# Nine spare products on TensorE in the last round of a recommendation forward pass, and an output copy moved up

## The chip, the cores and the metric

The kernel runs on one core of a Trainium2 chip. The metric is the device time of one execution in microseconds (us). The kernel is written with explicit engine programs: TensorE (PE), VectorE (DVE), ScalarE (ACT), GpSimd (POOL) and SyncE (SP) each run their own list of instructions in order and wait for one another through semaphores.

## The reference

The model takes 2048 samples, each with 13 dense features and 26 table indices:

```python
x = relu(dense @ W0 + b0)                 # 13 -> 512
x = relu(x @ W1 + b1)                     # 512 -> 256
dense_out = relu(x @ W2 + b2)             # 256 -> 64
emb = tables[f, idx[:, f]]                # 26 tables of 12500 x 64
gram = einsum('bid,bjd->bij', emb, emb)   # 26 x 26 for each sample
interact = gram[:, TRIU_I, TRIU_J]        # upper triangle, 325 values
return concatenate([dense_out, interact]) @ Wt + bt   # 389 -> 256
```

All is float32.

## The kernel before

The 2048 samples are cut into 32 units of 64 samples, and four units make a round, so there are 8 rounds (`r` = 0 to 7) of four units (`j` = 0 to 3). `n = 4 r + j` is the number of a unit.

**Gather.** POOL (`gather`, L280) fetches the table rows of a unit with 13 indirect DMAs, each of two fields of 64 samples, into `emb`. The 13 are cut into chunks of 8, 4 and 1 (`CHUNKS`), and each chunk of each `j` has its semaphore `rows_in[j][c]`. For nine of the units the last chunk is fetched by SP instead (`BY_HAND`). The last unit (round 7, `j` = 3, n = 31) isn't one of them: POOL fetches all of its 13 pairs, and the last of them is the last gather of the kernel.

**Transposes.** PE (`transposes`, L539) turns each pair of gathered fields in PSUM (`rowsT_ps`), chunk by chunk. It waits for the chunk's rows. DVE copies the even half and ACT the odd half of each chunk to `embT` (`embT_evac`, L182).

**Gram products.** PE (`gram_products`, L556) forms 16 products of a unit in two halves of 8 into `gram_ps`. It waits for the `embT` copies of the unit, of which DVE's copy of the last chunk is the last. DVE and ACT each copy 8 blocks from each half to `gram` (`gram_evac`, L196) and signal `gram_evac_dve` and `gram_evac_act`.

**Top product.** After each two units, PE (`top(r, q)`, q = 0 or 1) multiplies the 128 samples by the last weight: one product with `h2` (L563), which waits only for the MLP, and seven with `gram` (L569), which wait for all copies of both units. The result stands in the PSUM tile `mlp_ps[q]`. DVE copies it to `out_sb` (`out_evac`, L368), signals `out_ready[q]`, and ACT issues the store (`store`, L444).

**MLP.** The three dense layers of a round (L495, L503, L510) lie between the units on PE, in the same PSUM tiles `mlp_ps[0]` and `mlp_ps[1]`.

**Order on PE in the last round** (`tensor_round(7)`): transposes of unit 0, `top(6, 1)`, gram products of unit 0, transposes of unit 1, MLP, gram products of unit 1, MLP, transposes of unit 2, MLP, gram products of unit 2, and then, written out by hand,

```python
top(r, 0)
transposes(r, 3)
gram_products(r, 3)
# after the last round:
top(ROUNDS - 1, 1)
```

**Order on DVE in the last round** around unit 3: the `embT` copies of the three chunks of unit 3, `out_evac(7, 0)`, the `gram` copies of unit 3, `out_evac(7, 1)`. ACT copies `embT` and `gram` of unit 3 and then issues both stores.

An fp32 product stands in the profile as two MATMUL records: 16 gram products are x32, the seven of L569 are x14, the one with `h2` is x2.

Of the kernel before, what the change touches and what calls it, by code (L numbers as in the profile page):

```python
# [5 lines left out]
def bass_dlrm_forward(  # L6
# [25 lines left out]
    NO = wt.shape[1]  # L32
# [8 lines left out]
    ROUNDS = NU // UR  # L41
# [14 lines left out]
    CHUNKS = [range(0, 8), range(8, 12), range(12, NK)]  # L56
# [4 lines left out]
    BY_HAND = [4, 7, 10, 14, 17, 20, 23, 27, 30]  # L61
    LOADED = 32
    ROW = EMB * 4

    def col(t, g):
        return SQ * t + g - 2
# [11 lines left out]
    with ctx:  # L78
        def sb(name, shape, dt=fp32):
            return ctx.enter_context(nc.sbuf_tensor(name, shape, dt))  # L80

        def pb(name, shape, dt=fp32):
            return ctx.enter_context(nc.psum_tensor(name, shape, dt))

        def sem(name):
            return ctx.enter_context(nc.semaphore(name))

        ident = sb("ident", [P, P])
# [32 lines left out]
        w_gram = sb("w_gram", [P, NS, NO])  # L121
# [9 lines left out]
        mlp_ps = [pb(f"mlp_ps{i}", [P, 512]) for i in range(2)]  # L131
# [35 lines left out]
        out_ready = [sem(f"out_ready_{q}") for q in range(2)]  # L167
# [9 lines left out]
        def rowsT_evac(copy, c, odd, j):  # L177

            ks = CHUNKS[c]
            m = len(ks[odd::2])  # L180
            dst = embT[0:EMB, j % 2, :, 0:F].rearrange("p s (k x) -> p k x s", x=2)
            return copy(dst[:, ks.start + odd:ks.stop:2],  # L182
                        rowsT_ps[BANK[c]][odd * EMB:(odd + 1) * EMB, 0:m])
# [17 lines left out]
        def wait_if_any(eng, semaphore, count):  # L201

            if not isinstance(count, int) or count > 0:
                eng.wait_ge(semaphore, count)
# [4 lines left out]
        def _(sp):  # L210
# [13 lines left out]
            def fetch_rows(i, first, stop):  # L224
                n = BY_HAND[i]
                at = n % 2 * NP + n // 2
                for c0 in range(first, stop, LOADED):
                    _, offs = nc.values_load_multi_w_load_instructions(
                        hand_off[at:at + 1, c0:c0 + LOADED], engines=[sp.engine], min_val=0,
                        max_val=(F * VOCAB - 1) * ROW,  # L230
                        skip_runtime_bounds_check_because="DVE has clamped the rows to their tables")
                    for c, off in enumerate(offs, c0):
                        row = c % 2 * US + c // 2
                        sp.dma_start(by_hand[row:row + 1, i, :].bitcast(mybir.dt.uint8),
                                     tables_bytes[bass.ds(off, ROW)].rearrange("(a e) -> a e", a=1)
                                     ).then_inc(by_hand_in[i], 16)
# [55 lines left out]
        def _(dve):  # L292
# [39 lines left out]
            for x in range(2):  # L332
# [3 lines left out]
            dve.wait_ge(hand_idx_step, 3)  # L336
            nc.vector.tensor_scalar(hand_off[:, :], hand_row[:, :, :].rearrange("n s x -> n (s x)"), float(ROW),
                                    None, ALU.mult).then_inc(hand_idx_ready, 1)
# [8 lines left out]
            def embT_evac(r, j):  # L347

                n = r * UR + j

                wait_if_any(dve, gram_in_psum, (n - 1) * 2)
                for c in range(len(CHUNKS)):
                    dve.wait_ge(rowsT_in_psum[c], n + 1)
                    rowsT_evac(nc.vector.tensor_copy, c, 0, j).then_inc(embT_even[c], 1)

            def gram_blocks(r, j):

                if j % 2 == 0:
                    wait_if_any(dve, top_in_psum[j // 2], r)
                for half in range(2):  # L360
                    dve.wait_ge(gram_in_psum, (r * UR + j) * 2 + half + 1)
                    gram_evac(nc.vector.tensor_copy, DVE_BLOCKS, j, half).then_inc(gram_evac_dve, 1)

            def out_evac(r, q):
                dve.wait_ge(top_in_psum[q], r + 1)

                wait_if_any(dve, stored[q], r * 16)
                nc.vector.tensor_copy(out_sb[:, q, :], mlp_ps[q][:, 0:NO]).then_inc(out_ready[q], 1)  # L368

            def vector_round(r, first=False):  # L370
                for j in range(UR):
                    embT_evac(r, j)

                    if j == 0 and not first:
                        out_evac(r - 1, 1)
                    if j == 3:
                        out_evac(r, 0)
                    gram_blocks(r, j)

            vector_round(0, first=True)
            for r in range(1, ROUNDS):
                vector_round(r)
# [87 lines left out]
        def _(pe):  # L471
# [15 lines left out]
            def mlp_l0(r):  # L487
                for half in range(2):

                    wait_if_any(pe, out_ready[half], r)  # L490

                    nc.tensor.nop(nofuse=True)
                    for m in range(2):
                        c = 2 * half + m
                        last = nc.tensor.matmul(mlp_ps[half][:, m * RS:(m + 1) * RS], w0_sb[:, c * P:(c + 1) * P],  # L495
                                                xT[:, bass.ds(r * 2, 2), :], start=True, stop=True)
                    last.then_inc(l0_in_psum, 1)
# [16 lines left out]
            def transposes(r, j, chunks=range(len(CHUNKS))):  # L514
                n = r * UR + j
                for c in chunks:
                    ks = CHUNKS[c]
                    own = c == LAST and n in BY_HAND

                    if own:  # L520
                        pe.wait_ge(by_hand_in[BY_HAND.index(n)], 16 * P)
                    else:
                        earlier = sum(m in BY_HAND for m in range(j, n, UR)) if c == LAST else 0
                        pe.wait_ge(rows_in[j][c], (r + 1 - earlier) * (16 * len(ks)))

                    if c == LAST:
                        pe.wait_ge(embT_even[0], n + 1)
                        pe.wait_ge(embT_odd[0], n + 1)
                    else:
                        wait_if_any(pe, embT_even[c], n)  # L530
                        wait_if_any(pe, embT_odd[c], n)
                        if c == 0:
                            wait_if_any(pe, embT_even[LAST], n)
                    if len(ks) == 1:

                        nc.tensor.nop(nofuse=True)
                    for k in ks[::2]:
                        m = min(2, ks.stop - k)
                        last = nc.tensor.transpose(rowsT_ps[BANK[c]][0:m * EMB, (k - ks.start) // 2, :, :],  # L539
                                                   by_hand[:, BY_HAND.index(n), :] if own else emb[:, j, k:k + m, :],  # L540
                                                   ident[:, :])
                    last.then_inc(rowsT_in_psum[c], 1)

            def gram_products(r, j):
# [5 lines left out]
                for half in range(2):  # L550
# [6 lines left out]
                                                samples[:, :, 1:F], start=True, stop=True)  # L557
                    last.then_inc(gram_in_psum, 1)

            def top(r, q, slots=range(NS)):  # L560
                if slots.start == 0:
                    pe.wait_ge(h2_ready, r + 1)
                    nc.tensor.matmul(mlp_ps[q][:, 0:NO], h2[:, q * P:(q + 1) * P], wd_sb[:, :],  # L563
                                     start=True, stop=False)

                    pe.wait_ge(gram_evac_dve, (r * UR + 2 * q + 2) * 2)
                    pe.wait_ge(gram_evac_act, (r * UR + 2 * q + 2) * 2)
                for t in slots:
                    last = nc.tensor.matmul(mlp_ps[q][:, 0:NO], gram[:, q, t, :], w_gram[:, t, :],  # L569
                                            start=False, stop=(t == NS - 1))  # L570
                if slots.stop == NS:
                    last.then_inc(top_in_psum[q], 1)

            def tensor_round(r, first=False):

                transposes(r, 0)
                if not first:
                    top(r - 1, 1)
                gram_products(r, 0)
                transposes(r, 1)  # L580
                mlp_l0(r)
                gram_products(r, 1)
                mlp_l1(r)
                transposes(r, 2)
                mlp_l2(r)
                gram_products(r, 2)
                if first:

                    pe.wait_ge(w_top_in, 96)
                    pe.wait_ge(tri_zeroed, 1)  # L590

                if r == ROUNDS - 1:
                    top(r, 0)
                    transposes(r, 3)
                else:
                    transposes(r, 3, range(1))
                    top(r, 0, range(0, 3))
                    transposes(r, 3, range(1, 2))
                    top(r, 0, range(3, NS))
                    transposes(r, 3, range(2, 3))  # L600
                gram_products(r, 3)

            tensor_round(0, first=True)
            for r in range(1, ROUNDS):
                tensor_round(r)
            top(ROUNDS - 1, 1)

# [25 lines left out]
```

## Time and profile before

| | |
|---|---|
| time, median of 3 runs | 535.16 us (534.62 to 535.29) |
| time of the profiled execution | 534.57 us |
| its span, first to last instruction | 532.8 us |
| POOL busy | 385.4 us (72%) |
| PE busy | 351.4 us (66%), mean granted clock 0.776 |
| DVE, ACT busy | 206.3 us, 204.2 us |

The span is 1.8 us shorter than the time of the same execution. Times in the views count from the start of the span. The column PEclk is the clock granted to TensorE as a share of full speed: 1.00 is 2.4 GHz and 0.50 is 1.2 GHz, and a number between them is the mean over a stretch in which it changed. A matmul's recorded duration includes its latency, so that consecutive ones overlap in the records; what a run of them takes is read from the merged line of the timeline.

### The profile page before, as it was taken

How to read it: one execution, taken by the hardware profiler on the slowest of the kernel's cores; microseconds unless marked ns; L12 is line 12 of the kernel's file. 1: busy time of each engine (PE TensorE's matmuls, PEld its weight loads, DVE VectorE, ACT ScalarE, POOL GpSimd, SP SyncE). 2: the span in 40 equal slices, each digit the busy share in tenths (PEclk: the TensorE clock that was granted, in tenths of full speed). 3: DMA queues.
4: the chain of work that ended last, by engine and by line, in shares of the span. 5: the costliest groups of instructions: out<-in, count | busy, mean ns of one | idle time of the engine just before them, and what ended most of it. 6: DMA issues, size and time to landing. Idle time of an engine off the chain costs nothing.

```text
span 532.8 us, 8037 instructions
## 1 busy us (share of the span) xinstructions
PE 351.4 (66%) x1744; PEld 288.7 (54%) x1744; DVE 206.3 (39%) x648; ACT 204.2 (38%) x637; POOL 385.4 (72%) x414
## 2 busy tenths in 40 slices
PE   2347775586665863868646957469566586486956
PEld 1236654475454753757535846358555475465745
DVE  5632541443414444325343344143432443432533
ACT  2133541454315443235243443145431453423622
POOL 5777777777777777777777777777777777777740
PEclk9975986888867877759678688576886787875987
DMA  5122412221222222222122211222212212222210
GB/s 105 27 31 50 90 28 38 37 28 28 28 37 39 28 27 28 39 37 30 27 36 30 36 27 29 38 38 28 27 28 38 37 29 28 29 36 37 27 19 20
DMA packets 23182, 18.66 MB, mean 35 GB/s; under 512 B 12775, under 2 KB 16585, under 8 KB 23116
## 3 DMA queue, kind: packets, MB, share of 16 engines
q0 software_dynamic: 13024, 13.36, 18.0%
q1 hardware_dynamic: 6612, 2.52, 2.2%
q10 hardware_dynamic: 3498, 2.26, 1.3%
q8 instruction: 14, 0.23, 0.2%
q14 instruction: 34, 0.28, 0.2%
HBM read 15.20 MB, written 2.10 MB: 32 GB/s over the span
## 4 chain that ended last, share of the span: by engine, by line
POOL 72%; issue 23%; PE 2%; DMA 1%; DVE 0%; ACT 0%; POOLq 0%; ACTq 0%
POOL emb L280 72%; PE gram_ps L556 1%; PE mlp_ps L569 1%; DMA emb<-in_L_rec_tables_dram,row_idx 1%; DMA raw_idx<-n_r_sparse_features_dram 1%; ACT gram L196 0%; POOLq L78 0%; POOLq L275 0%; DVE out_sb L368 0%; PE rowsT_ps L539 0%; DVE embT L182 0%; DVE wrap L308 0%; DVE wrapped L312 0%; DVE row_idx L318 0%; DVE capped L309 0%
## 5 line engine op out<-in xcount | busy, mean ns | idle before, releaser
L280 POOL DMA_INDIRECT emb<-in_L_rec_tables_dram,row_idx x407 | 384.6, 945 | 127.6 <-issue 123.8
L196 ACT COPY gram<-gram_ps 32x48 f32<-32x48 f32 (+1 forms) x512 | 122.8, 240 | 137.1 <-PE gram_ps L556 131.2
L196 DVE COPY gram<-gram_ps 32x48 f32<-32x48 f32 (+1 forms) x512 | 121.7, 238 | 120.0 <-PE gram_ps L556 113.1
L539 PE MATMUL rowsT_ps<-ident,emb 128*128 128x128 f32 (+1 forms) x215 | 52.9, 356 | 165.4 <-DMA emb<-in_L_rec_tables_dram,row_idx 160.7
L556 PEld LDWEIGHTS gram_ps<-embT 128*128 128x128 f32 x1024 | 142.2, 225 | 16.2 <-issue 8.3
L556 PE MATMUL gram_ps<-embT 128*128 128x100 f32 x1024 | 146.3, 309 | 4.1 <-DVE embT L182 4.1
L539 PEld LDWEIGHTS rowsT_ps<-ident,emb 128*128 128x128 f32 (+1 forms) x215 | 28.9, 168 | 188.1 <-DMA emb<-in_L_rec_tables_dram,row_idx 153.3
L182 DVE COPY embT<-rowsT_ps 64x512 f32<-64x512 f32 (+2 forms) x96 | 64.9, 688 | 154.5 <-PE rowsT_ps L539 154.2
L182 ACT COPY embT<-rowsT_ps 64x512 f32<-64x512 f32 x64 | 54.0, 861 | 130.0 <-PE rowsT_ps L539 129.5
L569 PE MATMUL mlp_ps<-w_gram,gram 128*128 128x256 f32 x224 | 77.6, 514 | 1.7 <-ACT gram L196 1.7
L569 PEld LDWEIGHTS mlp_ps<-w_gram,gram 128*128 128x128 f32 x224 | 60.9, 275 | 15.6 <-DVE gram L196 2.1
L495 PE MATMUL mlp_ps<-xT,w_sb 13*128 13x256 f32 x64 | 30.2, 649 | 0.0
L503 PE MATMUL mlp_ps<-h,w_sb 128*128 128x256 f32 x128 | 29.1, 380 | 0.0
L503 PEld LDWEIGHTS mlp_ps<-h,w_sb 128*128 128x128 f32 x128 | 23.7, 190 | 2.9
L426 ACT ACTIVATE h<-mlp_ps,b_sb 128x256 f32<-128x256 f32 x32 | 13.4, 471 | 26.2 <-PE mlp_ps L495 26.2
L495 PEld LDWEIGHTS mlp_ps<-xT,w_sb 13*128 13x128 f32 x64 | 19.9, 326 | 6.5 <-issue 1.9
L368 DVE COPY out_sb<-mlp_ps 128x256 f32<-128x256 f32 x16 | 6.5, 408 | 41.6 <-PE mlp_ps L569 41.6
L563 PE MATMUL mlp_ps<-wd_sb,h 65*128 65x256 f32 x32 | 15.6, 588 | 0.0
L433 ACT ACTIVATE h<-mlp_ps,b_sb 128x256 f32<-128x256 f32 x16 | 6.7, 470 | 11.7 <-PE mlp_ps L503 11.7
L510 PE MATMUL mlp_ps<-h,w_sb 128*64 128x256 f32 x32 | 8.6, 392 | 0.0
L563 PEld LDWEIGHTS mlp_ps<-wd_sb,h 65*128 65x128 f32 x32 | 7.9, 303 | 0.1
L439 ACT ACTIVATE h<-mlp_ps,b_sb 64x256 f32<-64x256 f32 x8 | 3.8, 470 | 10.1 <-PE mlp_ps L510 10.1
(28 smaller groups left out, 33.0 us busy)
## 6 DMA issues: line engine op xcount, KB each, us to landing
by_hand<-in_L_rec_tables_dram SPq DMA_DIRECT2D x1152, 0.2 KB
emb<-in_L_rec_tables_dram,row_idx POOLq DMA_INDIRECT x407, 2.7
out_dram<-out_sb ACTq DMA_DIRECT2D x16, 128.0 KB, 2.1
w_gram<-w_tri SPq DMA_DIRECT2D x3, 192.0 KB
w_sb<-in_L_rec_W_dram SPq DMA_DIRECT2D x1, 512.0 KB
raw_idx<-n_r_sparse_features_dram SPq DMA_DIRECT2D x2, 182.0 KB, 4.0
w_gram<-w_tri SPq DMA_DIRECT2D x1, 224.0 KB
x_sb<-in_r_dense_features_dram ACTq DMA_DIRECT2D x1, 104.0 KB, 2.3
```

Source lines behind the costliest of these rows:

```text
L182: return copy(dst[:, ks.start + odd:ks.stop:2], rowsT_ps[BANK[c]][odd * EMB:(odd + 1) * EMB, 0:m])
L196: last = copy(gram[FP * g:FP * (g + 1), q, t0:NS, c0 + a0 * SQ + s:c0 + a1 * SQ:SQ], gram_ps[FP * s:FP * (s + 1), a0:a1, src:src + SQ * (N ...
L280: nc.gpsimd.indirect_dma_start(emb[:, j, k, :], None, tables_v[:, :], bass.IndirectOffsetOnAxis(ap=row_idx[:, r * UR + j, k:k + 1], axis=0 ...
L426: last = nc.scalar.activation(h0[:, c, :], mlp_ps[half][:, m * RS:(m + 1) * RS], ACT.Relu, bias=b0_sb[:, c:c + 1])
L433: last = nc.scalar.activation(h1[:, m, :], mlp_ps[0][:, m * RS:(m + 1) * RS], ACT.Relu, bias=b1_sb[:, m:m + 1])
L495: last = nc.tensor.matmul(mlp_ps[half][:, m * RS:(m + 1) * RS], w0_sb[:, c * P:(c + 1) * P], xT[:, bass.ds(r * 2, 2), :], start=True, stop ...
L503: last = nc.tensor.matmul(mlp_ps[0][:, m * RS:(m + 1) * RS], w1_sb[:, c, m * P:(m + 1) * P], h0[:, c, :], start=(c == 0), stop=(c == H0 // ...
L510: last = nc.tensor.matmul(mlp_ps[1][0:H2, 0:RS], w2_sb[:, c, :], h1[:, c, :], start=(c == 0), stop=(c == H1 // P - 1))
L539: last = nc.tensor.transpose(rowsT_ps[BANK[c]][0:m * EMB, (k - ks.start) // 2, :, :], by_hand[:, BY_HAND.index(n), :] if own else emb[:, j ...
L556: last = nc.tensor.matmul(gram_ps[:, a, 0:SQ * (F - 1)], samples.rearrange("p s f -> p (s f)"), samples[:, :, 1:F], start=True, stop=True)
L563: nc.tensor.matmul(mlp_ps[q][:, 0:NO], h2[:, q * P:(q + 1) * P], wd_sb[:, :], start=True, stop=False)
L569: last = nc.tensor.matmul(mlp_ps[q][:, 0:NO], gram[:, q, t, :], w_gram[:, t, :], start=False, stop=(t == NS - 1))
```

## The change

Five products of no use are added on PE between the first and the second chunk of the last unit's transposes, and four between its gram products and `top(7, 1)`. Each multiplies the identity by the first 256-column slot of `w_gram`, has the shape of a top product (128 x 128 by 128 x 256, fp32), and writes `mlp_ps[0]`, which nobody reads after `out_evac(7, 0)`. Before each of the two groups PE waits for `out_ready[0]` to reach 8, which is that copy. For it to come in time, DVE makes `out_evac(7, 0)` ahead of the `embT` copies of unit 3, and no longer behind them.

```diff
+    SPARE = [5, 4]
...
             def vector_round(r, first=False):
                 for j in range(UR):
+                    if r == ROUNDS - 1 and j == 3:
+                        out_evac(r, 0)
                     embT_evac(r, j)
 
                     if j == 0 and not first:
                         out_evac(r - 1, 1)
-                    if j == 3:
+                    if r < ROUNDS - 1 and j == 3:
                         out_evac(r, 0)
                     gram_blocks(r, j)
...
+            def spare(n):
+
+                pe.wait_ge(out_ready[0], ROUNDS)
+                for _ in range(n):
+                    nc.tensor.matmul(mlp_ps[0][:, 0:NO], ident[:, :], w_gram[:, 0, :], start=True, stop=True)
...
                 if r == ROUNDS - 1:
                     top(r, 0)
-                    transposes(r, 3)
+                    transposes(r, 3, range(1))
+                    spare(SPARE[0])
+                    transposes(r, 3, range(1, len(CHUNKS)))
                 else:
...
             for r in range(1, ROUNDS):
                 tensor_round(r)
+            spare(SPARE[1])
             top(ROUNDS - 1, 1)
```

## Rows read from the trace of the kernel before

**Rows 1.** The page's chain of work that ended last, by engine.
```profile
POOL 72%; issue 23%; PE 2%; DMA 1%; DVE 0%; ACT 0%; POOLq 0%; ACTq 0%
```

**Rows 2.** The same chain in order of time, 511 to 531 us: start, us, what.
```profile
511.70 0.94 POOL emb L280
512.64 0.30 issue
512.94 2.75 DMA emb<-in_L_rec_tables_dram,row_idx
515.70 0.14 issue
515.83 0.41 PE rowsT_ps L539
516.24 0.02 issue
516.26 0.37 DVE embT L182
516.63 0.04 issue
516.68 6.06 PE gram_ps L556 x32
...
524.50 0.25 ACT gram L196
524.75 0.14 issue
524.89 4.92 PE mlp_ps L569 x14
529.80 0.03 issue
529.83 0.42 DVE out_sb L368
```

**Rows 3.** Timeline of PE, last round: start, us, engine, line, [idle before, releaser].
```profile
501.89 3.81 PE L556 MATMUL gram_ps<-embT 128*128 128x100 f32 x32
505.55 0.62 PE L563 MATMUL mlp_ps<-wd_sb,h 65*128 65x256 f32 x2
506.00 3.19 PE L569 MATMUL mlp_ps<-w_gram,gram 128*128 128x256 f32 x14
509.51 0.66 PE L539 MATMUL rowsT_ps<-ident,emb 128*128 128x128 f32 x4 [0.33 <-DMA emb<-in_L_rec_tables_dram,row_idx]
514.48 0.64 PE L539 MATMUL rowsT_ps<-ident,emb 128*128 128x128 f32 x2 [4.31 <-DMA emb<-in_L_rec_tables_dram,row_idx]
515.83 0.39 PE L539 MATMUL rowsT_ps<-ident,emb 128*64 128x128 f32 x1 [0.71 <-DMA emb<-in_L_rec_tables_dram,row_idx]
516.68 6.05 PE L556 MATMUL gram_ps<-embT 128*128 128x100 f32 x32 [0.46 <-DVE embT L182]
522.57 0.62 PE L563 MATMUL mlp_ps<-wd_sb,h 65*128 65x256 f32 x2
524.89 4.91 PE L569 MATMUL mlp_ps<-w_gram,gram 128*128 128x256 f32 x14 [1.70 <-ACT gram L196]
```

**Rows 4.** Busy time by stretch: stretch, us, busy and (x started), PEclk, DMA.
```profile
502.00:510.00 8.00, 7.67 (x52) 6.84 (x52) 3.82 (x16) 4.33 (x17) 6.17 (x7) 1.00 0.22 28
510.20:514.50 4.30, 0.03 (x1) 0.03 (x1) 1.02 (x1) 1.02 (x1) 2.83 (x3) 1.00 0.17 25
514.60:516.70 2.10, 0.93 (x4) 0.27 (x4) 1.09 (x3) 0.66 (x1) 0.00 (x0) 0.50 0.09 16
518.00:521.40 3.40, 3.40 (x18) 3.40 (x18) 0.91 (x4) 0.92 (x4) 0.00 (x0) 0.50 0.01 2
521.40:522.50 1.10, 1.10 (x12) 1.10 (x12) 0.98 (x5) 1.00 (x5) 0.00 (x0) 1.00 0.03 7
522.50:524.80 2.30, 0.68 (x5) 0.28 (x3) 1.88 (x8) 1.90 (x8) 0.00 (x0) 1.00 0.16 56
524.80:528.20 3.40, 3.31 (x8) 2.72 (x9) 0.00 (x0) 0.00 (x0) 0.00 (x0) 0.50 0.00 1
```

**Rows 5.** Timeline of DVE and ACT around unit 3 of the last round, as Rows 3.
```profile
504.03 4.04 DVE L196 COPY gram<-gram_ps 32x48 f32<-32x48 f32 x16 [2.67 <-PE gram_ps L556]
510.28 1.02 DVE L182 COPY embT<-rowsT_ps 64x512 f32<-64x512 f32 x1 [2.21 <-PE rowsT_ps L539]
516.49 0.39 DVE L368 COPY out_sb<-mlp_ps 128x256 f32<-128x256 f32 x1
```

**Rows 6.** Busy time by stretch in two earlier rounds, columns as Rows 4.
```profile
186.00:188.50 2.50, 2.50 (x23) 2.36 (x22) 1.57 (x7) 1.59 (x7) 1.89 (x3) 1.00 0.23 27
188.50:190.30 1.80, 0.03 (x1) 0.00 (x0) 1.69 (x8) 1.71 (x8) 1.50 (x2) 1.00 0.23 35
190.30:192.00 1.70, 0.00 (x0) 0.00 (x0) 0.54 (x3) 0.51 (x3) 1.18 (x2) 0.50 0.23 27
...
477.00:478.80 1.80, 1.80 (x16) 1.49 (x14) 1.69 (x8) 1.71 (x8) 1.50 (x2) 1.00 0.27 34
478.80:480.40 1.60, 0.05 (x1) 0.00 (x0) 1.50 (x8) 1.52 (x8) 1.08 (x2) 1.00 0.15 26
480.40:482.00 1.60, 0.00 (x0) 0.00 (x0) 1.18 (x2) 1.17 (x2) 1.21 (x2) 0.51 0.14 21
```

## The prediction

> **What bounds the kernel now.** I read the page's chain first, then the chain in order of time at the end, then PE's timeline over the last round, and last the granted clock stretch by stretch. The chain says that the gathers on POOL and the steps between them are the kernel [rows 1]. Nothing that the diff touches lies under them: the last gather is issued at 512.94 [rows 2], and the diff begins on PE behind the first chunk of the last unit, at 510.2 [rows 3]. So the first 514 us stay as they are, and only the tail can move. The tail, from the last gather's landing to the end, is a single file: transpose, `embT` copy, 16 gram products in 6.06 us, the last `gram` copies, seven top products in 4.92 us, one output copy, the store [rows 2].
>
> The reader should look at what the same work took earlier in that round: 3.81 us for the 32 gram records and 3.19 us for the 14 top records [rows 3]. The clock column tells why. It is 1.00 from 502 through 514.5 (across 4.3 us in which PE had next to nothing to do), 0.50 from 514.6 until 521.4, 1.00 until 524.8, and 0.50 again until 528.2, after a stretch with 0.68 us of PE work in 2.3 [rows 4]. In the chain of now, PE is slow twice because it had been idle: 4.31 us before 514.48, and 1.70 us before 524.89 [rows 3].
>
> **The change part by part.**
>
> A spare product has the shape of a top product. At the full clock seven of these take 3.19 us [rows 3], 0.456 us each. At the half clock eight records start in 3.40 us [rows 4], so a product takes 0.85 us.
>
> *The moved copy.* DVE is idle from the last `gram` copies of unit 2 (508.07) until 510.28 [rows 5]. The top product ends at 506.00 + 3.19 = 509.19 [rows 3], so the copy runs from about 509.2 to 509.65 and is over 0.6 us before the `embT` copy that now stands behind it. Were that margin gone, the `embT` copy would still have 4 us before chunk 1. At its old place the copy ran beside the gram products and nobody waited for it. ACT's store of this output stays where it is in ACT's order. Cost and gain: 0.
>
> *The five spares.* Their wait is over at 509.65, before the chunk 0 transposes end at 509.51 + 0.66 = 510.17 [rows 3]. Five at 0.456 are 2.28 us: 510.17 to 512.45. Behind them in PE's queue are the transposes of chunk 1, whose rows land at 514.48, so 2.0 us are to spare. If all ran at the half clock (4.25 us) they would end at 514.4, still in time. Cost 0. What they can bring is a clock that is still up at 516.68. Here I had to choose. After them PE still sees 2.0 us of idleness, then transposes with gaps of 0.71 and 0.46 us, before the gram products [rows 3]: about 1 us of work in 4.2. Two earlier places are near this. In one, 2.50 us of dense work were followed by 1.8 us of idleness, and the clock fell at 190.3. In the other it fell at 480.4 after 1.6 us of idleness [rows 6]. Against them stands 510.2 to 514.5, where it held through 4.3 us [rows 4]. How soon it falls after a burst thus differs from place to place. With an idle stretch of 2.0 us followed by sparse work the earlier places speak for a fall before the gram products are well under way. I take 0 for this term; its other end is worked out under the rivals.
>
> *The four spares.* They follow the last gram record, in the place where the `h2` product starts now, 522.57 [rows 3]. The clock has been back since 521.4 [rows 4], so they take 4 x 0.456 = 1.82 us, until 524.39. The `h2` product takes 0.45 us (505.55 to 506.00 [rows 3]) and ends at 524.84. The seven products behind it wait for the last `gram` copy and start at 524.89 anyway. So the spares fit into the gap with 0.05 us left. I charge 0.05 us for this, since modelled ends of matmuls are no better than that; at most 0.15. Their effect: PE is now dense from 516.68 until the end. Where it was dense in this round, 7.67 us of 8 [rows 4], the clock stayed at 1.00. I therefore expect no fall at 524.8, and 3.19 us for the 14 records rather than 4.91 [rows 3]: a gain of 1.72 us.
>
> **The sum.** Of the profiled execution: 534.57 + 0 + 0 + 0.05 - 1.72 = 532.90 us. The median of the runs shown, 535.16, is 0.59 above the profiled one. If that difference lies in work that both kernels share, it is carried over: 533.49. If it comes from the clock rising at another place within the gram products, only some of it is. I take the time between them, 533.3 us. This is 0.35% under the median.
>
> The Trainium skill (TensorE: Matmul & The Clock Gate, the section "Why this matters for your kernels") tells to leave no long idle gap between bursts of matmuls, or the clock drops. For the second group rule and rows say the same. For the first group the rule would promise more than I take, since the longest gap shrinks from 4.31 to 2.0 us; by it the gram products too would run at the full clock, which is the second case below.
>
> **The cases.**
>
> 1. *Only the second gap counts* (chance 0.68), as worked out: about 533.3, from 532.5 to 534.1. The spread is that of the place at which the clock rises within the gram products: before's own runs differ by 0.7 us.
>
> 2. *The five spares hold the clock up until the gram products* (0.08). Then these and their copies go as in unit 2. There the last copy ended at 504.03 + 4.04 = 508.07 [rows 5], 6.18 us after the first gram record at 501.89 [rows 3]; in unit 3 it is 524.75 - 516.68 = 8.07 us [rows 2]. This saves 1.89 us. The transpose on the chain saves another 0.1. The four spares would then follow at 520.4 and, with `h2`, end near 522.7, about when the copies are done. With the 1.72 us the gain is 3.7 us: 530.9. The 4.3 us that the clock lasted after 510.2 speak for it, rows 6 against it. A part of it is likelier: a clock that falls within the gram products, for a few tenths of a us.
>
 Or the clock's changes lie elsewhere in the unprofiled runs, so that before already has the top product at full clock in some. Against this: such runs would stand at 534.57 - 1.72 = 532.85, and the three runs shown are at 534.62 to 535.29.
>
> 4. *Slower* (0.06). The four spares stand in front of the chain's work at the half clock. This needs a clock that comes back later than in the profile. If it is low throughout, the 32 gram records take 6.8 us (18 start in 3.40 [rows 4], a few late records among them, so 0.2 each is a round value) and end near 523.4. Four spares and `h2` at 0.85 are 4.25 us, until 527.7. The copies are done about 2.2 us after the last gram record, at 525.6. The seven products start 2.1 us late; with 1.72 us won back this is 0.4 us slower, and 2.1 us slower (537.2) where before would have had its clock up. It decides from the point at which the clock rises: each product run cold costs 0.4 us more than a warm one, so about four of the five must be cold to eat the gain of 1.72, a rise after 526. In the profile it rose at 521.4.
>
> **How the numbers follow.** A difference of 0.2% (1.07 us) is about what a measurement of this kernel can tell. Faster by more than that means under 534.09: nearly all of case 1 and case 2, 0.74. Within it: the edge of case 1 and case 3, 0.19. Slower: case 4 and noise, 0.07. The range runs from 532.2, which takes in a part of case 2, to 534.7, which takes in the lower half of case 3. Case 1 alone has 532.5 to 534.1.
>
> **What would show it in the profile after.** The steps are right if: the output copy of L368 stands near 509.2 on DVE; ten records of the spares' line run from 510.2 to 512.5 on PE, and the transposes of chunk 1 still wait for their rows until about 514.5; the gram products start near 516.7 and again take near 6 us, with a clock of 0.50 in their first part; eight records of the spares fill the gap before L563; the copies, and not PE, release the first record of L569, or PE comes within 0.1 us of them; and the 14 records of L569 take 3.2 us at a clock of 1.00. The third term is wrong if PE's own queue releases L569 more than 0.2 us late. The first group's term is wrong if the 32 gram records take well under 6 us. The whole is wrong if the clock falls at the start of L569 although PE had no gap.

## The result and the profile after

The changed kernel takes 532.99 us in the median of 22 executions (531.94 to 533.71); the kernel before, run beside it, 534.81 us (532.19 to 536.16, 22 executions). The ratio is 0.9973, 95% interval 0.9961 to 0.9986: faster by 0.27%, a small gain, but one whose interval doesn't reach 1. The ratio isn't the one of the medians, which is 0.9966; here it is that of the means. A second comparison, on one chip with other kernels, gave 533.07 us against 534.83 us, ratio 0.9962 (0.9946 to 0.9979). The forecast was 533.3 us.

The two lists of times differ in shape as well. Of the 22 executions of before, seven lie at 532.19 to 533.10 us and fifteen at 534.32 to 536.16, with a gap of 1.2 us between the groups. The times of the changed kernel lie close together, with no gap over 0.3 us. In the later sets before has 17 of 81 executions under 533.5 us, and the groups are less clearly apart: single ones stand at 533.75, 533.88 and 534.07 us.

The profiled execution took 532.93 us, with a span of 531.1 us. Its end, in the chain of work that ended last (start, us, what):

```profile
512.75 2.75 DMA emb<-in_L_rec_tables_dram,row_idx
515.50 0.14 issue
515.63 0.41 PE rowsT_ps L544
516.04 0.02 issue
516.06 0.38 DVE embT L185
516.44 0.04 issue
516.48 6.24 PE gram_ps L561 x32
522.72 1.75 PE mlp_ps L569 x8
524.48 0.43 PE mlp_ps L574 x2
524.91 3.27 PE mlp_ps L580 x14
528.18 0.02 issue
528.21 0.42 DVE out_sb L371
```

In [rows 2] ACT's `gram` copies stood between the gram products and the top product. Now PE's own queue does, with the spares (L569 in this kernel). The 14 top records (L580 here, L569 in the kernel before) took 4.92 us and take 3.27 us. The 32 gram records took 6.06 us and take 6.24.

PE's timeline of the same stretch, to be held against [rows 3]:

```profile
509.31 0.66 PE L544 MATMUL rowsT_ps<-ident,emb 128*128 128x128 f32 x4
509.81 2.32 PE L569 MATMUL mlp_ps<-w_gram,ident 128*128 128x256 f32 x10
514.47 0.44 PE L544 MATMUL rowsT_ps<-ident,emb 128*128 128x128 f32 x2 [2.33 <-DMA emb<-in_L_rec_tables_dram,row_idx]
515.63 0.39 PE L544 MATMUL rowsT_ps<-ident,emb 128*64 128x128 f32 x1 [0.73 <-DMA emb<-in_L_rec_tables_dram,row_idx]
516.48 6.24 PE L561 MATMUL gram_ps<-embT 128*128 128x100 f32 x32 [0.46 <-DVE embT L185]
522.56 1.91 PE L569 MATMUL mlp_ps<-w_gram,ident 128*128 128x256 f32 x8
524.31 0.60 PE L574 MATMUL mlp_ps<-wd_sb,h 65*128 65x256 f32 x2
524.91 3.26 PE L580 MATMUL mlp_ps<-w_gram,gram 128*128 128x256 f32 x14
```

The brackets tell the story: before L580 there is none, where before it was 1.70 us. Before the transposes of chunk 1 the idle time is 2.33 us instead of 4.31, and their rows still release them. DVE's timeline shows the moved copy and the last `gram` copies:

```profile
509.22 0.42 DVE L371 COPY out_sb<-mlp_ps 128x256 f32<-128x256 f32 x1 [1.17 <-PE mlp_ps L580]
510.08 1.16 DVE L185 COPY embT<-rowsT_ps 64x512 f32<-64x512 f32 x1 [0.44 <-PE rowsT_ps L544]
...
522.76 2.00 DVE L199 COPY gram<-gram_ps 32x48 f32<-32x48 f32 x8 [0.48 <-PE gram_ps L561]
528.21 0.42 DVE L371 COPY out_sb<-mlp_ps 128x256 f32<-128x256 f32 x1 [3.44 <-PE mlp_ps L580]
```

The copies end at 524.76 and PE comes to L580 at 524.91. In before the same wait took 0.14 us from the last copy (524.75) to the first record (524.89). The spares therefore cost about 0.01 us.

The granted clock by stretch (the columns of [rows 4]; PEclk is the third number from the right):

```profile
512.50:514.50 2.00, 0.03 (x1) 0.04 (x1) 0.00 (x0) 0.00 (x0) 0.94 (x1) 1.00 0.17 26
514.60:516.70 2.10, 0.92 (x4) 0.41 (x5) 0.97 (x2) 0.62 (x1) 0.00 (x0) 0.54 0.03 6
516.70:518.00 1.30, 1.30 (x7) 1.30 (x8) 0.00 (x0) 0.00 (x0) 0.00 (x0) 0.50 0.00 0
...
521.00:522.50 1.50, 1.50 (x13) 1.50 (x13) 1.22 (x5) 1.21 (x5) 0.00 (x0) 0.80 0.02 5
522.50:524.80 2.30, 2.30 (x12) 1.80 (x11) 1.91 (x8) 1.92 (x8) 0.00 (x0) 1.00 0.16 56
524.80:528.20 3.40, 3.37 (x15) 2.58 (x14) 0.00 (x0) 0.00 (x0) 0.00 (x0) 1.00 0.00 1
```

The reader should see two things. The fall after the first wait is still there: the clock goes to 1.2 GHz within 514.6 to 516.7, and the gram products begin at that level in spite of the five spares. The fall at 524.8 is gone: PE was busy for all of 522.5 to 524.8, against 0.68 of 2.30 us before, and the top product ran at 2.4 GHz. A second profile of the changed kernel (`changed_again`, 533.25 us) has 3.26 us for the 14 records at a clock of 1.00 as well; of its other executions only the times are known.

### The profile page after: what moved, and what is told of

Same layout as the page of the kernel before. It is cut to its first block, busy times and chain, and to the rows that moved or that the text cites. A ratio compares the mean times of both kernels' runs of the same rounds, so it can differ in the third digit from the quotient of the medians.

```text
span 531.1 us, 8073 instructions
## 1 busy us (share of the span) xinstructions
PE 352.5 (66%) x1762; PEld 290.6 (55%) x1762; DVE 206.5 (39%) x648; ACT 204.0 (38%) x637; POOL 384.9 (72%) x414
## 4 chain that ended last, share of the span: by engine, by line
POOL 72%; issue 23%; PE 2%; DMA 1%; DVE 0%; POOLq 0%
POOL emb L283 72%; PE gram_ps L561 1%; PE mlp_ps L580 1%; DMA raw_idx<-n_r_sparse_features_dram 1%; DMA emb<-in_L_rec_tables_dram,row_idx 1%; PE mlp_ps L569 0%; POOLq L81 0%; POOLq L278 0%; PE mlp_ps L574 0%; DVE out_sb L371 0%; PE rowsT_ps L544 0%; DVE embT L185 0%; DVE wrap L311 0%; DVE row_idx L321 0%; DVE wrapped L315 0%
## 5 line engine op out<-in xcount | busy, mean ns | idle before, releaser
L561 PEld LDWEIGHTS gram_ps<-embT 128*128 128x128 f32 x1024 | 143.1, 227 | 16.0 <-issue 8.3
L561 PE MATMUL gram_ps<-embT 128*128 128x100 f32 x1024 | 147.1, 311 | 4.1 <-DVE embT L185 4.1
L580 PE MATMUL mlp_ps<-w_gram,gram 128*128 128x256 f32 x224 | 74.1, 495 | 0.0
L580 PEld LDWEIGHTS mlp_ps<-w_gram,gram 128*128 128x128 f32 x224 | 58.8, 266 | 12.8 <-DVE gram L199 0.4
```

Of the source, the lines that this page charges most:

```text
L561: last = nc.tensor.matmul(gram_ps[:, a, 0:SQ * (F - 1)], samples.rearrange("p s f -> p (s f)"), samples[:, :, 1:F], start=True, stop=True)
```

## Experiments

All times are medians, each with its ratio to the kernel before as run on the same chip. The median of before was 534.97 us in the first two sets (35 and 27 executions) and 534.83 us in the third (19). Each set ran on another chip. Where kernels of different sets are compared below, these medians show how far that can be trusted: they differ by 0.14 us. What a profile shows, it shows of one execution of its kernel.

**The copy alone, each group alone, and too many spares.** The first set takes the change apart. Edits are against the changed kernel.

`move_only`:

```diff
-    SPARE = [5, 4]
+    SPARE = [0, 0]
```

> No spare products; only the output copy stands ahead of the last unit's embT copies. Theory A (the gain is the four spares in front of the top product, which keep the clock up): the copy is hidden at both places, so within 0.2 us of the kernel before, and the clock falls before L569 as there. Rival B (the earlier copy takes something off the path of the gram products): 0.5 us or more faster than before without any spare.

Measured: 534.89 us (532.2 to 535.46, 12 executions), ratio 0.9993 (0.9976 to 1.0009). No difference. In its profile 14 records of L580 take 4.95 us again, after an idle time of 1.70 us. Rival B falls. One point of the expectation was missed: the top product began at 525.47, and the clock fell behind its start, at 526.0, and not in front of it:

```profile
525.40:526.10 0.70, 0.64 (x3) 0.61 (x4) 0.00 (x0) 0.00 (x0) 0.00 (x0) 0.96 0.01 1
526.10:529.40 3.30, 3.30 (x10) 2.59 (x9) 0.00 (x0) 0.00 (x0) 0.00 (x0) 0.50 0.02 5
```

So a clock that is still up at the end of a wait can fall under the work behind it.

`second_only`:

```diff
-    SPARE = [5, 4]
+    SPARE = [0, 4]
```

> SPARE = [0, 4]: four spares in front of the last top product, none ahead of the second chunk. Theory A: all of the gain, 1.2 to 1.7 us under the kernel before, as the change with both groups. Rival C (the five spares carry a good part of it, by keeping the clock up into the gram products): at most half of the gain, under 0.8 us.

Measured: 533.01 us (532.36 to 533.67, 12 executions), ratio 0.9967 (0.9953 to 0.9981). This is the gain of the whole change, 533.0 us. In its profile the 14 records of L580 take 3.26 us at a clock of 1.00, although PE had been idle for 4.57 us in the first wait. Rival C falls.

`first_only`:

```diff
-    SPARE = [5, 4]
+    SPARE = [5, 0]
```

> SPARE = [5, 0]: five spares ahead of the second chunk, none in front of the top product. Theory A: within 0.3 us of the kernel before, and the 14 records of L569 start at the half clock again in most executions. Rival C: faster by more than 0.7 us, with gram products that run in part at the full clock.

Measured: 534.85 us (532.08 to 536.59, 12 executions), ratio 1.0003 (0.9983 to 1.0023). No gain on average, as theory A has it. Ten of the 12 executions stand at 533.48 us or more. The profiled one, 532.08 us, is one of the other two, so that no profile shows the half clock that was expected of most; it shows what a short time can come from. Its PE timeline:

```profile
515.55 0.27 PE L544 MATMUL rowsT_ps<-ident,emb 128*64 128x128 f32 x1 [0.93 <-DMA emb<-in_L_rec_tables_dram,row_idx]
516.27 5.44 PE L561 MATMUL gram_ps<-embT 128*128 128x100 f32 x32 [0.46 <-DVE embT L185]
521.55 0.62 PE L574 MATMUL mlp_ps<-wd_sb,h 65*128 65x256 f32 x2
524.04 3.26 PE L580 MATMUL mlp_ps<-w_gram,gram 128*128 128x256 f32 x14 [1.87 <-DVE gram L199]
```

and its clock by stretch:

```profile
514.20:516.30 2.10, 0.72 (x4) 0.32 (x4) 1.02 (x2) 0.67 (x1) 0.00 (x0) 1.00 0.12 16
516.30:519.90 3.60, 3.60 (x18) 3.60 (x18) 0.02 (x1) 0.02 (x1) 0.00 (x0) 0.53 0.00 0
519.90:522.00 2.10, 2.10 (x18) 1.87 (x17) 1.97 (x9) 2.00 (x9) 0.00 (x0) 1.00 0.02 4
522.00:524.00 2.00, 0.17 (x1) 0.00 (x0) 1.81 (x8) 1.81 (x8) 0.00 (x0) 1.00 0.19 66
524.00:527.30 3.30, 3.26 (x14) 2.58 (x14) 0.00 (x0) 0.00 (x0) 0.00 (x0) 1.00 0.00 0
```

There are no spares in front of the top product, PE is idle for 1.87 us, longer than the 1.70 of [rows 3], and yet the clock stays up. Here it had come back at 519.9 and not at 521.4, so PE had run at 2.4 GHz for longer when the gap began. With the times this suggests that the same program finds its clock up or down at L580, execution by execution, and that the four spares keep it up in all: the 22 times of the changed kernel, none over 533.71 us, fit that. It is not shown execution by execution, since each kernel has one profile and the changed one two.

`second_eight`:

```diff
-    SPARE = [5, 4]
+    SPARE = [5, 8]
```

> SPARE = [5, 8]: four spares more than the gap holds. Theory A with its sizes: the gap holds four products at 0.456 us, so four more put the top product 1.8 us later, at a clock still up; it ends 1.8 us after the changed kernel and within 0.4 us of the kernel before. Rival D (the spares are cheap in the queue because PE overlaps them with the products behind): under 0.9 us later than the changed kernel.

Measured: 534.48 us (533.17 to 535.01, 12 executions), ratio 0.9997 (0.9982 to 1.0011). The chain of its profile:

```profile
522.39 3.48 PE mlp_ps L569 x16
525.87 0.43 PE mlp_ps L574 x2
526.30 3.04 PE mlp_ps L580 x14
```

Eight products take 3.48 us, 0.44 each. DVE's last `gram` copy ended at 524.44; with the 0.14 us that the wait takes, L580 could have begun at 524.58, and its first record began at 526.14: 1.56 us late, against 1.8 expected. The median is 1.5 us above that of `second_only` on the same chip, and 0.5 us under before, where at most 0.4 was expected. Rival D falls: what doesn't fit in the gap is paid for nearly in full.

**More in the first wait, thinner spares, fewer spares.** The second set asks where five spares were too few and whether it is the clock at all.

`filled`:

```diff
-    SPARE = [5, 4]
+    SPARE = [9, 1, 1, 4]
...
-                    transposes(r, 3, range(1, len(CHUNKS)))
+                    transposes(r, 3, range(1, 2))
+                    spare(SPARE[1])
+                    transposes(r, 3, range(2, 3))
+                    spare(SPARE[2])
...
-            spare(SPARE[1])
+            spare(SPARE[3])
             top(ROUNDS - 1, 1)
```

> SPARE = [9, 1, 1, 4]: nine spares ahead of the second chunk, one between the second and the third, one behind the third, four in front of the top product, so that PE has no gap over 0.7 us in the tail. Theory A (what counts is how much work PE does in the wait, and five were too few to reach over it): the gram products run at the full clock in 3.8 us, their copies end 1.9 us sooner, and the time is 531.0 us, 1.9 under the changed kernel and 3.5 to 4 under the median of before. Rival E (the spares, added at each gap, delay the chain by as much as the clock gives back): within 0.5 us of the changed kernel.

Measured: 530.81 us (530.39 to 530.88, 6 executions), ratio 0.9935 (0.9914 to 0.9957). PE's timeline:

```profile
509.97 4.05 PE L569 MATMUL mlp_ps<-w_gram,ident 128*128 128x256 f32 x18
514.43 0.44 PE L544 MATMUL rowsT_ps<-ident,emb 128*128 128x128 f32 x2 [0.41 <-DMA emb<-in_L_rec_tables_dram,row_idx]
514.71 0.60 PE L569 MATMUL mlp_ps<-w_gram,ident 128*128 128x256 f32 x2
515.79 0.27 PE L544 MATMUL rowsT_ps<-ident,emb 128*64 128x128 f32 x1 [0.49 <-DMA emb<-in_L_rec_tables_dram,row_idx]
515.90 0.60 PE L569 MATMUL mlp_ps<-w_gram,ident 128*128 128x256 f32 x2
516.52 3.81 PE L561 MATMUL gram_ps<-embT 128*128 128x100 f32 x32
```

The gram products take 3.81 us, as in unit 2 of [rows 3], and the spread has shrunk to 0.5 us. The time is that of the prediction's second case, 530.9 us, but that case expected it of five spares, and here it takes eleven before the gram products. Rival E falls: the rows of both chunks still release their transposes, so the added spares are hidden.

`nine_first`:

```diff
-    SPARE = [5, 4]
+    SPARE = [9, 4]
```

> SPARE = [9, 4]: four spares more in the first wait than the change has, none around the third chunk. Theory A: between the changed kernel and the filled one, 0.3 to 1.5 us under the changed kernel, differing from execution to execution by where the clock falls. Rival C' (the number of spares in the first wait doesn't matter as long as the gaps around the third chunk are open): within 0.3 us of the changed kernel.

Measured: 531.88 us (530.31 to 532.51, 10 executions), ratio 0.9943 (0.9925 to 0.9961): 1.1 us under the changed kernel's 533.0 and 1.1 above the filled one, with executions from near the filled one's time to 1.7 us over it. In its profile (532.51 us) the clock was still up at 516.80 and fell by 517.3, 0.5 us into the gram products, which took 5.44 us. Rival C' falls.

`thin_spares`:

```diff
-                    nc.tensor.matmul(mlp_ps[0][:, 0:NO], ident[:, :], w_gram[:, 0, :], start=True, stop=True)
+                    nc.tensor.matmul(mlp_ps[0][:, 0:NO], ident[0:ND, :], w_gram[0:ND, 0, :], start=True, stop=True)
```

> SPARE = [5, 4], but each spare product contracts over the first 13 rows only and not over 128, at the same 256 columns. Theory A with the clock as the only mechanism: the spares take the same time in PE's queue; if the chip counts them as work, the gain is that of the changed kernel (1.4 us or more); if it doesn't, the clock falls at L569 as before and the gain is gone, within 0.4 us of the kernel before. Rival F (the gain has to do with PE's queue being occupied, such as weight loads being ready, and not with the clock): the full gain at a clock of 0.50 in L569.

Measured: 534.94 us (534.15 to 535.56, 12 executions), ratio 1.0014 (0.9999 to 1.0028). The gain is gone. Timeline and clock by stretch:

```profile
522.46 1.99 PE L569 MATMUL mlp_ps<-w_gram,ident 13*128 13x256 f32 x8
524.37 1.22 PE L574 MATMUL mlp_ps<-wd_sb,h 65*128 65x256 f32 x2
525.39 4.38 PE L580 MATMUL mlp_ps<-w_gram,gram 128*128 128x256 f32 x14
```

```profile
522.50:524.40 1.90, 1.90 (x10) 1.38 (x9) 1.74 (x8) 1.76 (x8) 0.00 (x0) 0.99 0.12 41
524.40:527.80 3.40, 3.40 (x9) 2.77 (x9) 0.14 (x1) 0.15 (x1) 0.00 (x0) 0.50 0.05 15
```

This is the experiment that ties the gain to the clock and to what a spare does. The eight spare records stand in the same gap and take 1.99 us, where the full ones take 1.91. PE has no idle time at all from 522.5 to 524.4. Still the clock falls at 524.4, and the product with `h2` and the first part of L580 run at 1.2 GHz. Rival F falls: an occupied queue is worth nothing by itself. The first group is thin too, but it can't be the reason, since `second_only` has no first group and keeps its clock. Whether it is the number of rows that counts, or what is multiplied in them, these runs don't separate. Part of the gain is lost in the queue as well: the slow `h2` product ends at 525.6 in the chain, 1.1 us behind the last `gram` copy (524.5), and holds up L580.

`second_two`:

```diff
-    SPARE = [5, 4]
+    SPARE = [5, 2]
```

> SPARE = [5, 2]: half of the gap in front of the top product stays open. Theory A: two products leave 0.9 us of idleness in the gap where the kernel before has 1.7; I expect most of the gain, within 0.4 us of the changed kernel. Rival G (the gap must be closed entirely): half of the gain or less, 0.8 us or more above the changed kernel.

Measured: 533.14 us (532.22 to 534.54, 12 executions), ratio 0.9977 (0.9961 to 0.9993), within 0.15 us of the changed kernel. In its profile PE is idle for 0.86 us before L580, whose records take 3.26 us. Rival G falls as far as the median goes. Two of the 12 executions, 534.26 and 534.54, are above everything that the changed kernel showed; whether they lost the clock can't be seen, since neither was profiled.

**The changed kernel again, the smallest edit, and the filled one without its second group.** The third set ran on one chip.

`changed_again` is the changed kernel without an edit.

> The changed kernel itself, beside the two below on one chip. Theory A: 1.4 to 1.8 us under the kernel before in the median, with its executions between 531.9 and 533.7.

Measured: 533.07 us (531.76 to 533.44, 8 executions), ratio 0.9962 (0.9946 to 0.9979).

`four_alone`, against the kernel before, with the same `spare` function:

```diff
+            spare(4)
             top(ROUNDS - 1, 1)
```

> The smallest edit: the kernel before with four spares in front of the last top product, the output copy at its old place behind the embT copies. Theory A: the copy is over at 516.9, long before the spares at 522.6, so the edit gives the whole gain, 533.0 us. Rival B (the earlier copy has a part in it): 0.5 us or more above the changed kernel.

Measured: 533.46 us (532.21 to 535.09, 12 executions), ratio 0.9979 (0.9964 to 0.9993). It is 0.4 us above the changed kernel, 0.45 above `second_only`, and the intervals overlap. Three of the 12 executions, 534.10, 534.26 and 535.09 us, are above all 30 of the changed kernel. In the profile (533.48 us) the clock is at 0.50 from 512.7 until 523.0, and the 32 gram records take 6.98 us against 6.24 in the changed kernel. It is back only 0.1 us before the first spare, at 523.10:

```profile
522.90:525.40 2.50, 2.50 (x13) 1.94 (x12) 1.91 (x8) 1.92 (x8) 0.00 (x0) 0.99 0.15 52
```

A clock that rose a little later would have made the spares slow and costly, as in the prediction's fourth case. Whether that is what the three executions are, no profile shows. Most of the gain is in this one line. Whether the other two edits add the last 0.2 to 0.4 us is not settled; `move_only` and `first_only` show nothing of it.

`filled_no_second`, against `filled`:

```diff
-    SPARE = [9, 1, 1, 4]
+    SPARE = [9, 1, 1, 0]
```

> SPARE = [9, 1, 1, 0]: the waits before the gram products filled, the gap in front of the top product left open. Theory A: the gram products always run at the full clock in 3.8 us; in front of the top product PE is idle for 1.8 us, and in part of the executions the clock falls there: a median of 530.8 to 532.5, with a spread of up to 1.7 us. Rival H (once the gram products are fast the second group does nothing): the median and the spread of the filled kernel, 530.8 and 0.5 us.

Measured: 532.45 us (532.05 to 532.58, 6 executions), ratio 0.9952 (0.9938 to 0.9967). Its PE timeline:

```profile
516.29 3.81 PE L561 MATMUL gram_ps<-embT 128*128 128x100 f32 x32
519.94 0.62 PE L574 MATMUL mlp_ps<-wd_sb,h 65*128 65x256 f32 x2
522.54 4.74 PE L580 MATMUL mlp_ps<-w_gram,gram 128*128 128x256 f32 x14 [1.98 <-DVE gram L199]
```

Rival H falls: the second group is worth 1.6 us in the filled kernel too. Theory A had the sign and just the edge of its range, but not the spread. I expected some executions to keep their clock through the gap, and the six times lie within 0.5 us, as if all had lost it. In the profile it fell at 522.1, inside the gap.

## Why the prediction was right

**What is bound where.** Right. Until 512.75 the chain is the gathers as before (the last is issued 0.19 us earlier in this execution), and all of the gain lies behind 524.8. The reason given for the slow stretches, that PE had been idle, is too simple: in `first_only` the top product was at the full clock behind 1.87 us of idleness, and in `thin_spares` it was at the half clock behind none.

**The moved copy, 0.** Right. It ran at 509.22 to 509.64, 0.44 us before the `embT` copy behind it, and `move_only` has a ratio of 0.9993.

**The five spares, 0.** Right in cost and, on average, in effect. Their records stand from 509.81 to 512.13, 0.4 us earlier than worked out, because they began beside the last transposes, and their successors waited 2.33 us more for rows. The clock still fell before the gram products, as the two places of [rows 6] had suggested, and `first_only` is at 1.0003. The other end of that term was real too, but needs more work: nine spares gained another 1.1 us in the median, with executions from 530.31 to 532.51, and the filled kernel, which adds one spare on each side of the third chunk, 2.2 us. The Trainium skill (TensorE: Matmul & The Clock Gate, "Why this matters for your kernels") advises against long idle gaps between bursts. As the prediction read it, the gram products of the changed kernel should have run at the full clock; they took 6.24 us, and here the measurement decides. In its direction the traces agree: the filled kernel, with no gap over 0.5 us behind 510, stands at a clock of 1.00 throughout. As a rule on gaps alone it doesn't decide between the runs here: with a longest gap of 2.33 us the clock fell, in `nine_first` with one of 1.05 it fell, and with thin spares it fell behind no gap at all.

**The four spares, +0.05 and -1.72.** Right. They cost 0.01 us, and L580 went from 4.91 to 3.26, a gain of 1.65 where 1.72 was expected. The sum for the profiled execution was 532.90 us, and the profiled one after took 532.93. Two small terms cancel in it: the earlier gathers (-0.19) and a clock that rose 0.2 us later, at 521.6, within gram products that had begun 0.2 us earlier (+0.18 on L561). That the total comes within 0.03 us is therefore luck; that the gain is this one term is not.

**The step that was weak** is in the third case. It argued against executions of before with the top product at full clock: the three executions shown stood at 534.62 to 535.29, and such a one would stand at 532.85. Seven of the 22 executions of before stood at 532.19 to 533.10, mean 532.60, and the profile of `first_only`, a kernel with the same work behind the gram products, has such a time with L580 at full clock; no execution of before with such a time was profiled. Of all 103 executions of before, 24 are under 533.5 us. Three executions were too few to see a group that holds about a quarter. So the gain comes in the other executions: fifteen of before average 535.11, all 22 average 534.31, and all 22 of the changed kernel 532.88, a gain of 1.43 us or 0.27% in the mean where the medians differ by 1.82. What the case described came true, but its number, no difference, did not: its 0.18 was the chance of that number, and the groups of times were there all along. With the interval at 0.9961 to 0.9986, "within 0.2%" is not far off. The other half of that case, that the chip doesn't take the spares for work, is not so for these and is what `thin_spares` shows for spares of 13 rows.

**The rival on the other side**, spares run at the half clock, wasn't seen in a profile, though `four_alone` came within 0.1 us of it. Its 6.8 us for cold gram products don't follow from 0.2 us a record, which gives 6.4; but in `four_alone`, at 0.50 until 523.0, the first spare began 6.82 us behind the first gram record. What the rival needs, a product in the gap that takes double, occurred in `thin_spares` with the `h2` product (1.15 us in the chain, where 0.43 is its price at the full clock).

## What to carry to other kernels

When the same instructions take twice as long near the end as in the middle of a kernel, look at the granted clock over them and at what TensorE did just before. A wait there can be filled with products of no use, if they fit into the wait; here they had to be of full height, 128 rows and not 13. Count the gap in such products first: here four fit and cost nothing, and eight gave nearly the whole gain back. Where the median of a few runs is compared at 0.3%, take a dozen or more: a kernel can have two groups of times, and a filler that removes the slower one changes the median by more than the mean. The best version here is the filled one, 530.81 us, at a ratio of 0.9935 to before.

## What the runs showed of the hardware that was not expected

A spare product over 13 rows takes as long on PE as one over 128 rows (eight records in 1.99 us and 1.91 us) but did not keep the clock: it fell to 1.2 GHz at 524.4 with PE busy for all of the 1.9 us before, in the place where with full spares it stayed at 2.4 GHz. All 12 executions with thin spares lie at 534.15 us or more. PE's busy share alone didn't tell whether the clock would hold.

After nearly the same idle time, the clock at the top product was down in the profile of before (1.70 us of idleness) and up in that of `first_only` (1.87 us). In the first it had been back since 521.4 and in the second since 519.9. It had also fallen at different points. In before it fell at 514.6, 2.1 us ahead of the gram products, in `first_only` at 516.5, 0.2 us into them. `nine_first` is like `first_only`: it fell at 517.3, 0.5 us into them, was back by 520.8, and the 32 records took 5.44 us in both, against 6.05 in before. So in these three traces a clock that fell under the dense work was back sooner after its start (3.6 and 3.9 us) than one that fell in the sparse stretch ahead of it (4.7 us). What sets the point of the fall, in nearly the same tail, no run here shows.
